# Token-major outputs, the norm factor applied to z, and one PSUM accumulation for wo, in a chunked delta-rule attention layer

## The chip, the cores and the metric

The kernel runs on the 8 cores of one Trainium2 chip, one batch row per core, with no exchange between cores. The time is device microseconds of the slowest core. All arithmetic is float32. The engines are named as the profile names them: PE (TensorE), with its weight loads as PEld, DVE (VectorE), ACT (ScalarE), POOL (GpSimd), and SP, which only issues DMAs.

## The reference

One layer with a gated delta-rule attention (32 heads of 128, 256 tokens, width 256), a gated feed-forward, then a second feed-forward with ternary weights, with layer norms after both. What matters here is the attention's end:

```
q, k, v = silu(conv4(h @ wq)), silu(conv4(h @ wk)), silu(conv4(h @ wv))
g       = -exp(A_log) * softplus(h @ f_a @ f_b + dt_bias)
o       = delta rule over the tokens (state decayed by exp(g), corrected by beta * k (v - k S))
og      = o * sigmoid(h @ g_a @ g_b)
og      = og * rsqrt(mean(og * og, over the 128 of a head) + 1e-6)
x       = x + (og * onorm_w) @ wo          # summed over all 32 heads
```

## The kernel before

Sixteen steps, each with two heads. Two heads and two chunks of 128 tokens make four 128x128 blocks, the `CH` = 4 blocks of every tile of 512 columns. Inside a chunk the kernel builds the token-by-token products by halving: seven levels `pairs_level(0..6)` on PE (L393); after each level DVE scales q and k (`level_kq`, L989) and POOL scales the other k (`level`, L1204) and multiplies the decay totals (L1207). In step with these a triangular inverse grows level by level: `inverse_p` (L412 to L420), `inverse_xt` (L446 to L455), with `copy_low` and `one_minus_p` on DVE, `copy_xt` on ACT and `turn_x` on DVE (L1050) between them.

The work is a pipeline written out by hand: every engine has a function `slot(t, ...)` that lists its work in order for steps of different age: `f` = t+1 (front: projections, taps), `m` = t (middle: sums, level 0), `b` = t-1 (back: levels 1 to 6), `o` = t-2 (outp: state and outputs), `l` = t-3 (last: norm and wo). An engine takes its list strictly in order, and semaphores join the lists. After every fourth step (`ahead`) the slot also makes the decays of the next four steps, with `decay_*` on DVE and ACT and two table loads on ACT.

The end of a step, which the change touches: `gate` (PE, L467) and `gate_tanh` (ACT, L779) make the gate; `outputs` (PE, L520 and L522) makes o with the head's channels on the partitions and tokens along the columns; `gated_output` (DVE, L1076) makes `z_T` = (1 + tanh) o; `square_z` (ACT, L810) squares it; `z_sums` (PE, L532) sums the squares over the partitions with 16 small matmuls against ones; `output_squares` (DVE, L1083) adds the epsilon and `output_norms` (POOL, L1226) takes the power -1/2, giving one factor per token and head, `f_norm`. `scale_wo` (ACT, L816) multiplies wo by the norm's weight. `output_product(s, 0)` and `(s, 1)` (PE, L544) multiply z by wo for the first and the second head of the step, and after each `y_add` (DVE, L1060) adds the result times `f_norm` to `y_sb` in SBUF.

PE's order in a slot around this, with the step each item works on: `project(0)` f, `turn_k` o, `pairs_level(1)` b, `first_u` o, `z_sums` l, `inverse_p(1)` b, `first_state` o, `pairs_level(2)` b, `inverse_xt(1)` b, `output_product(l, 0)`, `state_k` o, `inverse_p(2)` b, `pairs_level(3)` b, `inverse_xt(2)` b, `second_u` o, `output_product(l, 1)`, `inverse_p(3)` b, `pairs_level(4)` b, `inverse_xt(3)` b, `outputs` o, `sums` m, `inverse_p(4)` b, `project(1)` f, `pairs_level(5)` b, and so on. POOL's order in the same time: `level(0)` and `level(1)` of b, `output_norms` l, then `level(2)` to `level(4)` of the same step.

An fp32 matmul stands as two PE instructions in the profile, each with its weight load; a PE transpose as one.

Of the kernel before, what the change touches and what calls it, by code (L numbers as in the profile page):

```python
# [20 lines left out]
P = 128  # L21
# [21 lines left out]
GAP = 8  # L43
# [57 lines left out]
def attention(nc, ins, ctx, bank, x_sb, y_sb, ident, n2w, powers, onorm, ffn_w):  # L101
# [83 lines left out]
    gate_th = sb("gate_th", [P, COLS])  # L185
    z_T = sb("z_T", [P, COLS])
    z_sq = sb("z_sq", [P, COLS])
    w_on = sb("w_on", [P, 2, D])
# [3 lines left out]
    PJ, AB, PB, XB, XTB, MB = bank[0:2], bank[2], bank[4], bank[5], bank[3], bank[6:8]  # L192
# [29 lines left out]
    ssq_mm, f_arg_ready, f_ready = sem("ssq_mm"), sem("f_arg_ready"), sem("f_ready")  # L222
    wo_scaled, y_mm, y_added = sem("wo_scaled"), sem("y_mm"), sem("y_added")
# [28 lines left out]
    with nc.Block() as block:  # L252
        @block.sync
        def _(sp):
# [37 lines left out]
            for s in range(2, STEPS + 2):  # L292
# [9 lines left out]
                if 3 < s:  # L302
                    sp.wait_ge(wo_scaled, s - 3)
                    load_wo(s - 2)
# [3 lines left out]
        def _(pe):  # L308
# [34 lines left out]
            def sums(s):  # L343
# [6 lines left out]
                need(pe, y_added, 2 * (s - 2))  # L350
# [73 lines left out]
            def inverse_x(s):  # L424

                pe.wait_ge(p_ready, COPIED_LEVELS * s + LOW)
                for n in range(CH):
                    mm = pe.matmul(XB[0:HALF, n * BLK:(n + 1) * BLK], X[:, s % 2, 1, n * P:n * P + HALF],
                                   IP_high[:, n * HALF:n * HALF + BLK], start=True, stop=True)
                mm.then_inc(x_mm, 1)  # L430
# [29 lines left out]
            def gate(s):  # L460
# [5 lines left out]
                for e in range(2):  # L466
                    mm = pe.matmul(PJ[1][:, e * S:(e + 1) * S], g_b[:, s % 2, e * HD:(e + 1) * HD], gaT[:, :],  # L467
                                   start=True, stop=True)
# [44 lines left out]
            def outputs(s):  # L513
# [5 lines left out]
                for n in range(CH):  # L519
                    mm = pe.matmul(MB[0][:, chunk(n)], u_tok[:, n, :], BT[:, last, chunk(n)], start=True, stop=(n % 2 == 0))  # L520
                    if n % 2:
                        mm = pe.matmul(MB[0][:, chunk(n)], state[:, n // 2, :], kq[:, last, 1, chunk(n)],  # L522
# [3 lines left out]
            def z_sums(s):  # L526

                pe.wait_ge(ssq_ready, s + 1)
                pe.wait_ge(k_ready, capped(s + 2))
                for n in range(CH):  # L530
                    for b, rows in enumerate(blocks):
                        mm = pe.matmul(MB[1][rows, n * GAP:(n + 1) * GAP], block_cols(z_sq, n, b), ones[:, :],  # L532
                                       start=True, stop=True)
                mm.then_inc(ssq_mm, 1)

            def output_product(s, i):

                if i == 0:
                    pe.wait_ge(wo_scaled, s + 1)
                    pe.wait_ge(f_arg_ready, s + 1)  # L540
                else:
                    pe.wait_ge(y_added, 2 * s + 1)
                for n in range(2):
                    mm = pe.matmul(MB[1][:, n * D:(n + 1) * D], z_T[:, chunk(2 * i + n)], w_on[:, i, :],  # L544
                                   start=True, stop=True)
                mm.then_inc(y_mm, 1)

            def slot(t, front, middle, back, outp, last, ahead):
# [16 lines left out]
                if last:  # L565
                    z_sums(l)
# [7 lines left out]
                if last:  # L574
                    output_product(l, 0)
# [8 lines left out]
                if last:  # L584
                    output_product(l, 1)
# [8 lines left out]
                if back:  # L594
                    inverse_p(4, b)
                if front:
# [52 lines left out]
        def _(act):  # L649
# [74 lines left out]
            def copy_x(s):  # L724
# [3 lines left out]
                               XB[0:HALF, 0:CH * BLK].rearrange("p (n i) -> p n i", n=CH), ACT.Copy).then_inc(x_high, 1)  # L728
# [46 lines left out]
            def gate_tanh(s):  # L775
# [3 lines left out]
                act.activation(gate_th[:, :], PJ[1][:, :], ACT.Tanh, scale=0.5).then_inc(gate_ready, 1)  # L779
# [26 lines left out]
            def square_z(s):  # L806
# [3 lines left out]
                act.activation(z_sq[:, :], z_T[:, :], ACT.Square).then_inc(ssq_ready, 1)  # L810

            def scale_wo(s):

                act.wait_ge(wo_in[s % 2], 16 * (s // 2 + 1))
                need(act, y_mm, 2 * s)
# [691 lines left out]
```

## Time and profile before

| what | value |
|---|---|
| timed runs (3) | median 588.44 us, 587.09 to 589.41 |
| profiled execution, slowest core (2): span from first to last instruction | 585.9 us |
| spans of the eight cores | 567.5 to 585.9 us |
| mean granted TensorE clock of core 2 | 0.921 |
| busy: PE / DVE / ACT / POOL | 493.1 / 394.5 / 288.8 / 234.6 us |
| DMA: mean 51 GB/s; instruction queue of PE | 90 packets, 1.47 MB |

Of the profiled execution the profile gives the span alone, so what lies around it is read from the timed runs. The granted clock is 1 at full speed (2.4 GHz) and 0.5 at the lower of the two levels (1.2 GHz); values between are means over a stretch. Matmuls overlap in PE's pipeline, so a group's cost is read from the start of one group to the start of the next, not from its duration. "issue" as the reason of a wait means that the engine waited for nothing that the profile shows.

### The profile page before, as it was taken

What the parts mean: (1) busy time and instruction counts of PE and PEld (TensorE: products, weight loads), DVE (VectorE), ACT (ScalarE), POOL (GpSimd) and SP (SyncE); (2) the same over time, 40 slices, a digit from 0 to 9 for tenths busy, and PEclk for the clock granted to TensorE, in tenths of its full rate; (3) what the DMA queues carried; (4) which work ended last, traced back from release to release, by engine and by line L of the source; (5) the groups of instructions that cost most, each with busy time, mean ns of one, the idle gap of its engine ahead of it and who ended that gap; (6) DMA issues with size and microseconds to landing.
All of it is one profiled execution on the core that took longest, in us unless ns stands there. A gap on an engine that the chain in (4) does not pass through costs nothing. (4 is left out here: it accounts for less than half of the span.)

```text
span 585.9 us, 26471 instructions; the slowest of 8 cores (567.5 to 585.9 us)
## 1 busy us (share of the span) xinstructions
PE 493.1 (84%) x11364; PEld 405.2 (69%) x11364; DVE 394.5 (67%) x1026; ACT 288.8 (49%) x703; POOL 234.6 (40%) x320
## 2 busy tenths in 40 slices
PE   2757899988798989879989897999899979776975
PEld 1535678777587877767878776777787767655863
DVE  3558677977587869776877796778697756223334
ACT  3622456674355457744545577545455644421110
POOL 3013555354365542545446435364545645210000
PEclk9969698999999989899999998799899989676988
DMA  7974022002020101020201010102000000000000
GB/s 177 305 206 146 5 66 71 15 22 102 21 65 21 67 22 65 22 95 12 82 21 67 22 65 22 56 13 84 20 13 23 4 22 3 2 1 1 1 0 18
DMA packets 17636, 30.00 MB, mean 51 GB/s; under 512 B 4016, under 2 KB 13808, under 8 KB 17520
## 3 DMA queue, kind: packets, MB, share of 16 engines
q1 hardware_dynamic: 17520, 28.31, 15.6%
q8 instruction: 90, 1.47, 1.1%
q14 instruction: 26, 0.21, 0.1%
HBM read 28.04 MB, written 0.26 MB: 48 GB/s over the span
## 5 line engine op out<-in xcount | busy, mean ns | idle before, releaser
L1204 POOL TENSOR_TENSOR ksuf<-ksuf,totals 128x256 f32<-128x256 f32 x96 | 67.8, 706 | 191.4 <-PE bank L393 191.4
L942 DVE SCALAR_TENSOR_TENSOR conv<-bank,conv_all,conv 128x253 f32<-128x253 f32 (+2 forms) x288 | 124.5, 474 | 15.0 <-ACT conv L689 7.4
L339 PE MATMUL bank<-hT,w_qkv 128*128 128x256 f32 x384 | 103.6, 417 | 12.5 <-DVE conv L942 12.5
L339 PEld LDWEIGHTS bank<-hT,w_qkv 128*128 128x128 f32 x384 | 74.5, 204 | 25.3 <-DVE conv L942 8.0
L989 DVE TENSOR_TENSOR kq<-kq,totals 128x512 f32<-128x512 f32 x96 | 74.5, 776 | 14.6 <-PE bank L393 14.6
L393 PE MATMUL bank<-kq,ksuf 128*32 128x32 f32 (+2 forms) x2944 | 68.7, 207 | 7.9 <-issue 5.6
L393 PEld LDWEIGHTS bank<-kq,ksuf 128*32 128x32 f32 (+1 forms) x2944 | 52.8, 117 | 25.4 <-issue 19.4
L689 ACT ACTIVATE conv<-bank,conv_all 128x256 f32<-128x256 f32 x96 | 40.0, 471 | 52.1 <-PE bank L339 51.7
L1008 DVE COPY_PREDICATED low<-masks_low,bank 128x128 f32<-128x128 int32 x80 | 27.9, 349 | 24.7 <-PE bank L393 24.5
L446 PE MATMUL bank<-X_low,IP_low 32*32 32x16 f32 x2048 | 32.0, 182 | 13.1 <-issue 9.2
L734 ACT ACTIVATE X_low<-bank 128x64 f32<-128x64 f32 x64 | 14.3, 224 | 57.5 <-PE bank L446 57.3
L412 PE MATMUL bank<-X_low,low 32*32 32x16 f32 x2048 | 30.5, 183 | 12.9 <-DVE X_low L1050 6.8
L412 PEld LDWEIGHTS bank<-X_low,low 32*32 32x32 f32 x2048 | 23.9, 110 | 21.8 <-issue 15.2
L1207 POOL TENSOR_TENSOR totals<-totals 128x128 f32<-128x128 f32 (+4 forms) x80 | 38.8, 486 | 0.0
L446 PEld LDWEIGHTS bank<-X_low,IP_low 32*32 32x32 f32 x2048 | 25.2, 109 | 18.9 <-issue 14.2
L544 PE MATMUL bank<-w_on,z_T 128*128 128x256 f32 x128 | 37.0, 414 | 1.4 <-DVE y_sb L1060 1.0
L1204 POOL TENSOR_TENSOR ksuf<-ksuf,decay 128x256 f32<-128x256 f32 x16 | 19.6, 1223 | 41.0 <-DVE kq L989 38.9
L1060 DVE SCALAR_TENSOR_TENSOR y_sb<-bank,f_norm,y_sb 128x256 f32<-128x256 f32 x64 | 27.8, 476 | 9.0 <-PE bank L544 8.8
L1213 POOL TENSOR_TENSOR kq<-ksuf,decay 128x512 f32<-128x512 f32 x16 | 20.3, 1269 | 28.9 <-ACT ksuf L705 28.9
L1050 DVE STREAM_TRANSPOSE X_low<-X_low 128x128 f32<-128x128 f32 x64 | 19.6, 307 | 16.3 <-ACT X_low L734 15.6
L720 ACT ACTIVATE X<-X_low 32x256 f32<-32x256 f32 x64 | 26.5, 414 | 1.9 <-DVE X_low L1050 1.0
L520 PE MATMUL bank<-high,u_tok 128*128 128x128 f32 x128 | 25.8, 333 | 1.8 <-issue 1.8
(156 smaller groups left out, 994.9 us busy)
## 6 DMA issues: line engine op xcount, KB each, us to landing
w_qkv<-in_w_qkv SPq DMA_DIRECT2D x16, 768.0 KB, 4.4
w_o<-in_wo SPq DMA_DIRECT2D x16, 256.0 KB, 2.7
w<-in_w SPq DMA_DIRECT2D x3, 1024.0 KB, 12.8
f_b<-in_f_b SPq DMA_DIRECT2D x4, 512.0 KB, 7.7
g_b<-in_g_b SPq DMA_DIRECT2D x16, 128.0 KB, 2.2
gate_T<-in_gate SPq DMA_DIRECT2D x1, 704.0 KB, 15.9
up_T<-in_up SPq DMA_DIRECT2D x1, 704.0 KB, 8.8
down_T<-in_down SPq DMA_DIRECT2D x1, 640.0 KB, 8.7
```

Of the source, the lines that this page charges most:

```text
L339: mm = pe.matmul(PJ[i % 2][:, e * S:(e + 1) * S], w_qkv[:, s % 2, i, k, e * HD:(e + 1) * HD], hT[:, k, :], start=(k == 0), stop=(k == KD - 1))
L393: mm = pe.matmul(ab_view(l)[c:c + w, :, n, into], ksuf[:, s % 2, n * P + c:n * P + c + w], rhs[:, :, :, 1, :], start=True, stop=True)
L412: mm = pe.matmul(PB[rows, n * HB:(n + 1) * HB], low[rows, l, n * BLK:(n + 1) * BLK], halves(X_low[rows, s % 2, 0, n * BLK:(n + 1) * BLK], ...
L446: mm = pe.matmul(XTB[rows, n * HB:(n + 1) * HB], IP_low[rows, l - 1, n * BLK:(n + 1) * BLK], halves(X_low[rows, s % 2, 1, n * BLK:(n + 1) ...
L544: mm = pe.matmul(MB[1][:, n * D:(n + 1) * D], z_T[:, chunk(2 * i + n)], w_on[:, i, :], start=True, stop=True)
L689: op = act.activation(conv[:, i, e * S:(e + 1) * S], PJ[i % 2][:, e * S:(e + 1) * S], ACT.Copy, scale=conv_all[:, i, head, TAPS - 1:TAPS])
L942: op = dve.scalar_tensor_tensor(out=acc, in0=PJ[i % 2][:, e * S:(e + 1) * S - back], scalar=conv_all[:, i, head, TAPS - 1 - back:TAPS - ba ...
L989: dve.tensor_tensor(view, view, tot.unsqueeze(1).unsqueeze(3).to_broadcast([P, 2, r, m]), ALU.mult).then_inc(kq_up, 1)
L1008: dve.copy_predicated(out, mask, src).then_inc(b_ready, 1)
L1060: op = dve.scalar_tensor_tensor(out=y, in0=MB[1][:, n * D:(n + 1) * D], scalar=f_norm[:, 2 * i + n:2 * i + n + 1], in1=y, op0=ALU.mult, op ...
L1204: pool.tensor_tensor(view, view, right.unsqueeze(2).to_broadcast([P, right.shape[1], m]), ALU.mult).then_inc(ks_up, 1)
L1207: pool.tensor_tensor(total(s, l + 1), tot[:, :, 0], tot[:, :, 1], ALU.mult).then_inc(total_up, 1)
```

## The change

z is made token-major. In `outputs` the two operands of each matmul change places, so tokens are on the partitions; `gate` swaps its operands too, and `gate_tanh` writes the columns in the matching order. `square_z` now sums along the row with the ACT accumulator, so PE's `z_sums` goes. POOL, after taking the power, multiplies z by the factor (`scale_z`). PE turns the scaled z back with four transposes (`turn_z`), ACT copies it to SBUF and multiplies by the norm's weight on the way (`copy_z`), so `scale_wo` goes. All steps' wo products accumulate in one PSUM bank, `YB`, which starts from x by a matmul with the identity; `y_add` goes, and one copy at the end brings `YB` to `y_sb`. `XB` moves into a free part of bank 4 to free that bank.

The diff, cut to its core:

```diff
-    PJ, AB, PB, XB, XTB, MB = bank[0:2], bank[2], bank[4], bank[5], bank[3], bank[6:8]
+    PJ, AB, PB, XTB, YB, MB = bank[0:2], bank[2], bank[4], bank[3], bank[5], bank[6:8]
+    XB = PB[0:HALF, CH * HALF:CH * (HALF + BLK)]
 # SP
-                    sp.wait_ge(wo_scaled, s - 3)
+                    sp.wait_ge(y_mm, s - 3)
                     load_wo(s - 2)
 # PE, sums
-                need(pe, y_added, 2 * (s - 2))
+                need(pe, zT_ready, s - 2)
 # PE, gate
-                for e in range(2):
-                    mm = pe.matmul(PJ[1][:, e * S:(e + 1) * S], g_b[:, s % 2, e * HD:(e + 1) * HD], gaT[:, :],
+                for c in range(TILES):
+                    mm = pe.matmul(PJ[1][:, c * 2 * HD:(c + 1) * 2 * HD], gaT[:, chunk(c)], g_b[:, s % 2, :],
 # PE, outputs
-                    mm = pe.matmul(MB[0][:, chunk(n)], u_tok[:, n, :], BT[:, last, chunk(n)], start=True, stop=(n % 2 == 0))
+                    mm = pe.matmul(MB[0][:, chunk(n)], BT[:, last, chunk(n)], u_tok[:, n, :], start=True, stop=(n % 2 == 0))
...
-            def z_sums(s):
-                pe.wait_ge(ssq_ready, s + 1)
+            def turn_z(s):
+                pe.wait_ge(z_scaled, s + 1)
                 pe.wait_ge(k_ready, capped(s + 2))
                 for n in range(CH):
-                    for b, rows in enumerate(blocks):
-                        mm = pe.matmul(MB[1][rows, n * GAP:(n + 1) * GAP], block_cols(z_sq, n, b), ones[:, :],
-                                       start=True, stop=True)
-                mm.then_inc(ssq_mm, 1)
-            def output_product(s, i):
...
+                    mm = pe.transpose(MB[1][:, chunk(n)], z_norm[:, n, :], ident[:, :])
+                mm.then_inc(z_turned, 1)
+            def output_product(s):
+                pe.wait_ge(zT_ready, s + 1)
+                pe.wait_ge(wo_in[s % 2], 16 * (s // 2 + 1))
+                if s == 0:
+                    pe.matmul(YB[:, :], ident[:, :], x_sb[:, :, :].rearrange("p c d -> p (c d)"), start=True, stop=False)
+                for e in range(2):
+                    for c in range(TILES):
+                        mm = pe.matmul(YB[:, c * D:(c + 1) * D], z_T[:, chunk(2 * e + c)], w_o[:, s % 2, e, :],
+                                       start=False, stop=(s == STEPS - 1 and e == 1 and c == 1))
                 mm.then_inc(y_mm, 1)
 # PE, slot
                 if outp:
                     first_u(o)
-                if last:
-                    z_sums(l)
...
                     inverse_xt(1, b)
-                if last:
-                    output_product(l, 0)
...
                     second_u(o)
                 if last:
-                    output_product(l, 1)
+                    turn_z(l)
...
                     inverse_p(4, b)
+                if last:
+                    output_product(l)
                 if front:
                     project(1, f)
 # ACT
-                act.activation(z_sq[:, :], z_T[:, :], ACT.Square).then_inc(ssq_ready, 1)
-            def scale_wo(s):
...
+                for n in range(CH):
+                    op = act.activation(z_junk[:, n, :], z[:, s % 2, n, :], ACT.Square, accum_out=z_ssq[:, n:n + 1])
+                op.then_inc(ssq_ready, 1)
+            def copy_z(s):
+                act.wait_ge(z_turned, s + 1)
+                need(act, y_mm, s)
+                act.activation(z_T[:, :], MB[1][:, :], ACT.Copy, scale=onorm[:, :]).then_inc(zT_ready, 1)
 # ACT, slot
-                if outp:
-                    scale_wo(o)
...
                     copy_u1(b)
+                if outp:
+                    copy_z(o)
                 if front:
                     silu(0, f)
 # DVE: y_add goes from its two places; output_squares moves from behind decay_soft(0) to ahead of copy_low(1)
...
+            dve.wait_ge(y_mm, STEPS)
+            dve.tensor_copy(y_sb[:, :, :], YB[:, :].rearrange("p (c d) -> p c d", c=TILES)).then_inc(y_done, 1)
 # POOL
+            def scale_z(s):
+                pool.wait_ge(f_ready, s + 1)
+                need(pool, z_turned, s)
+                pool.tensor_tensor(z_norm[:, :, :], z[:, s % 2, :, :], f_norm[:, :].unsqueeze(2).to_broadcast([P, CH, HD]),
+                                   ALU.mult).then_inc(z_scaled, 1)
...
                 if last:
                     output_norms(l)
+                    scale_z(l)
```

## Rows read from the trace of the kernel before

**Rows 1.** The page, part 1: busy us (share of the span) xinstructions of each engine.

```profile
PE 493.1 (84%) x11364; PEld 405.2 (69%) x11364; DVE 394.5 (67%) x1026; ACT 288.8 (49%) x703; POOL 234.6 (40%) x320
```

**Rows 2.** Windows: stretch, us, PE busy us (instructions), granted clock, DMA share, GB/s.

```profile
300.00:330.00 30.00, 27.88 (x804) 1.00 0.13 44
360.00:390.00 30.00, 27.00 (x667) 0.83 0.13 42
```

**Rows 3.** Timeline of PE, step 9 (steady): start us, us, what, count.

```profile
318.81 0.46 PE L393 MATMUL bank<-kq,ksuf 128*32 128x32 f32 x32
...
319.84 0.44 PE L532 MATMUL bank<-ones,z_sq 128*32 128x8 f32 x32
320.21 0.44 PE L412 MATMUL bank<-X_low,low 32*32 32x16 f32 x32
...
321.98 1.13 PE L544 MATMUL bank<-w_on,z_T 128*128 128x256 f32 x4
322.95 0.61 PE L502 MATMUL bank<-state,kq 128*128 128x128 f32 x4
...
323.86 0.46 PE L393 MATMUL bank<-kq,ksuf 128*32 128x32 f32 x32
...
325.32 1.03 PE L544 MATMUL bank<-w_on,z_T 128*128 128x256 f32 x4
326.28 0.44 PE L412 MATMUL bank<-X_low,low 32*32 32x16 f32 x32
```

**Rows 4.** Timeline of PE, step 1, which has no output work beside it.

```profile
80.97 0.46 PE L393 MATMUL bank<-kq,ksuf 128*32 128x32 f32 x32
...
85.36 0.46 PE L393 MATMUL bank<-kq,ksuf 128*32 128x32 f32 x32
...
87.15 0.20 PE L412 MATMUL bank<-X_low,low 32*32 32x16 f32 x2 [0.32 <-DVE X_low L1050]
```

**Rows 5.** Groups by line: busy us, mean ns | idle before, releaser.

```profile
L369 PE MATMUL bank<-ident,v_silu 128*128 128x128 f32 x64 | 10.4, 286 | 0.0
L1213 POOL TENSOR_TENSOR kq<-ksuf,decay 128x512 f32<-128x512 f32 x16 | 20.3, 1269 | 28.9 <-ACT ksuf L705 28.9
L1060 DVE SCALAR_TENSOR_TENSOR y_sb<-bank,f_norm,y_sb 128x256 f32<-128x256 f32 x64 | 27.8, 476 | 9.0 <-PE bank L544 8.8 <-issue 0.2
L816 ACT ACTIVATE w_on<-w_o,onorm 128x512 f32<-128x512 f32 x16 | 11.6, 727 | 0.6 <-PE bank L544 0.5
```

**Rows 6.** Timeline of POOL in the steady step.

```profile
319.39 0.75 POOL L1204 TENSOR_TENSOR ksuf<-ksuf,totals 128x256 f32<-128x256 f32 x1 [1.45 <-PE bank L393]
...
320.91 1.00 POOL L1226 TENSOR_TENSOR f_norm<-f_arg,powers 128x4 f32<-128x4 f32 x1
321.88 0.66 POOL L1204 TENSOR_TENSOR ksuf<-ksuf,totals 128x256 f32<-128x256 f32 x1
```

**Rows 7.** Timeline of DVE in the steady step.

```profile
319.59 1.10 DVE L989 TENSOR_TENSOR kq<-kq,totals 128x512 f32<-128x512 f32 x1
...
322.62 0.72 DVE L989 TENSOR_TENSOR kq<-kq,totals 128x512 f32<-128x512 f32 x1
...
325.75 0.30 DVE L1050 STREAM_TRANSPOSE X_low<-X_low 128x128 f32<-128x128 f32 x1
```

**Rows 8.** The chain that ended last: start us, us, what.

```profile
529.51 0.92 ACT f_sq L1381 x4
```

**Rows 9.** Timeline of PE, step 10, whose decays were just made.

```profile
360.33 0.44 PE L412 MATMUL bank<-X_low,low 32*32 32x16 f32 x32 [1.46 <-DVE X_low L1050]
```

**Rows 10.** Timeline of ACT in step 10.

```profile
358.32 1.28 ACT L681 ACT_TABLE_LOAD   x1
```

**Rows 11.** Timeline of SP's DMA issues.

```profile
330.28 0.38 SPq L265 DMA_DIRECT2D w_o<-in_wo  x1
```

**Rows 12.** The page, part 6: DMA issues, KB each, median us from issue to landing.

```profile
w_qkv<-in_w_qkv SPq DMA_DIRECT2D x16, 768.0 KB, 4.4
```

**Rows 13.** Waits of PE: us in total, times, longest us.

```profile
PE bank L446 <- issue: 9.2, 12, 1.9
```

## Prediction before the run

> **What bounds the kernel now.** I read the busy times first. PE is busy for 84% of the span, POOL for 40% [rows 1]. In a stretch at full clock PE works 27.88 of 30 us, in one with a granted clock of 0.83 it works 27.00 [rows 2]. So the sixteen steps are paced by PE's own list, and a change gains only if it takes time out of that list, or out of a chain that PE waits for. I then read one steady step (9) instruction by instruction. Three moments mark it: PE starts level 1 (`pairs_level(1)`) at 318.81, level 3 at 323.86 and `inverse_p(3)` at 326.28 [rows 3]. From 318.81 to 326.28, 7.47 us, PE has no idle time there. Into that time the kernel put the output work of an older step: `z_sums` from 319.84 to 320.21, 0.37 us; `output_product` 0 from 321.98 to 322.95, 0.97 us; `output_product` 1 from 325.32 to 326.28, 0.96 us [rows 3]. What the stretch costs without them can be read too: step 1 runs when no step has outputs yet, and takes 80.97 to 85.36 to 87.15, so 4.39 and 1.79 us, 6.18 in all [rows 4]. Taking 2.30 us of PE work away gives back only 1.29. The rest is a chain level by level through DVE and POOL, and PE's output work is now its filling.
>
> **The change part by part.**
>
> *PE's list.* `z_sums` goes: −0.37 us. `turn_z` comes: four 128x128 transposes, 10.4 us for sixteen steps of `turn_v` [rows 5], so 0.65 us. The two products become one of the same eight instructions: 0.97 + 0.96 = 1.93 us, but they leave the filled stretch and stand between `inverse_p(4)` and `project(1)`, where PE has no wait to put them into. Swapping the operands in `gate` and `outputs` keeps counts and shapes: nothing. PE's own sum is +0.28 us per step; what matters is that 1.93 us is added in full behind the stretch, and how much of it the stretch gives back.
>
> *Level 1 to level 3.* PE's own work there falls by 0.37 + 0.97 us. But POOL gets `scale_z` between `output_norms` and level 2 of the same step. POOL's list now: level 1 at 319.39, the power at 320.91 for 1.00 us, level 2 directly behind it at 321.88 for 0.66 [rows 6]. It is a tight list; `f_arg` coming earlier on DVE gains nothing, as the power has to wait for POOL's level 1. `scale_z` is not in this trace; the nearest row is POOL's 128x512 product of two f32 tiles, 1269 ns [rows 5]. It can't be much below that, as 256 columns take 0.66 [rows 6]. So `scale_z` runs from 321.88 to 323.15 and level 2 ends at 323.81 at the earliest; level 3 on PE waits for it and starts near 323.87, where it starts today: all 1.34 us removed there become a wait. The upper bound adds DVE's `level_kq(2)`, queued at 322.62 for 0.72 us [rows 7] and so in the middle of `scale_z`. DVE's `level_kq(1)` took 1.10 us beside a POOL product [rows 7], 0.38 more than 0.72, so such pairs don't run freely together. If `level_kq(2)` waits for `scale_z` and then goes ahead of POOL's level 2 (or behind it), level 3 starts at 323.15 + 0.72 + 0.66 = 324.53. Bounds per step: no POOL wait at all, 4.39 us as in step 1 (−0.66 against 5.05); POOL without a clash +0.01; with it +0.67. I take the upper one, as `level_kq(1)` is the nearest row.
>
> The Trainium skill (SBUF — State Buffer, "SBUF: two separate sides") says of this pair that a DVE operation with two SBUF inputs and a GpSimd operation that reads SBUF take the shared ports as an exclusive lock for a whole instruction. By that rule it is +0.67, and a reading in which they share freely gives +0.01; the 1.10 us agrees with the rule in direction, though it lengthened by less than a whole POOL instruction.
>
> *Level 3 to `inverse_p(3)`.* Today 2.42 us; without product 1 and with `turn_z`, 2.42 − 0.96 + 0.65 = 2.11. The DVE chain (`level_kq(3)`, `copy_low(3)`, `turn_x(2)`) ended at 325.75 + 0.30 = 326.05 [rows 7], 2.19 after level 3; in step 1 `inverse_p(3)` came after 1.79 [rows 4]. So 2.11 to 2.19: −0.27.
>
> *DVE and ACT.* DVE loses `y_add`, 27.8 us in 64 instructions [rows 5]. It isn't what PE waits for in a steady step, so that buys nothing here. ACT loses `scale_wo` (727 ns [rows 5]) and gains `copy_z`, one 128x512 pass that I price the same. One square becomes four with sums; two such of 256 columns with their sum reads took 0.92 us [rows 8], so four of 128 take 0.9 to 1.8 in place of about 0.6. ACT has room before `copy_xt(6)`, whose reader `first_u` comes only after level 1. `copy_z` stands before `silu(0)`, `squares` and `copy_xt(3)`; what waits behind these (`turn_x(3)`, then `inverse_p(4)`) is over 2 us later on PE. Cost: nothing; without that cover up to 1 us a step.
>
> *Steps 2, 6 and 10* follow the slots that make the decays. There `inverse_p(3)` waits 1.46 us for `turn_x(2)` [rows 9], held by ACT's decays and a table load of 1.28 us [rows 10]. Nothing in the change shortens that list, so the stretch gives back nothing and the product is added whole: +1.93 to +2.3 (`first_u` a little later through the squares); I take 2.0.
>
> *Queues.* SP's `load_wo` now waits for `y_mm` of the combined product, not for `wo_scaled`; behind it in SP's queue stand the next `load_qkv`, `load_fb` and `load_gb`. Today w_o for step 9 goes out at 330.28 [rows 11]; the new wait ends near 332, before `project(1)`, and the w_qkv load behind it, 4.4 us to landing [rows 12], is used by `project(0)` over ten us later. Nothing; if it were late, `project(0)` would stall.
>
> *The end.* After the last z: four squares, `f_arg`, power, `scale_z`, transposes, copy, product, copy of the bank, one after another, in place of squares, sums, two products with two `y_add`. By the prices above +2 to +3 us, of which about 2 come back in the last two slots, where the products and `y_add` leave the path. I take +1. At the start `y_sb` = x goes from DVE to one PE matmul: nothing.
>
> *The sum.* A steady step: +0.67 − 0.27 + 1.93 = 2.33. PE's idle with no visible cause (issue) also falls into the stretch, 9.2 us in all before one line, L446 [rows 13], and a wait for POOL will hide part; I take off 0.4: 1.9. Eleven such steps: 20.9. Three of the other kind: 6.0. End: 1. More PE idle should bring some more time at the lower of the two clock levels (1.2 for 2.4 GHz): 2, an estimate between 0 and 10, as the stretch with 0.83 lacks 5.1 us of full clock in its 30 [rows 2], and two more such would be 10. Together +29.9 on the span of 585.9 gives 615.8. The three timed runs lie 1.2 to 3.5 us above that span (median 588.44, so 2.5): **618 us**.
>
> **The rivals.** *The chain through POOL is not what ends last* (a cheaper `scale_z`, or level 3 waiting for DVE only): −0.66 − 0.31 + 1.93 = +0.96 per steady step; with 0.3 off for hidden idle, 11 x 0.66 + 3 x 1.9 + 1 = 14, so 602. *Clash and clock both bad*: 11 x 2.33 + 3 x 2.3 + 2 + 10 = 45, so 633. *Faster, by instruction supply*: PE's waits named issue stand mostly among the tiny matmuls, with 9.2 us before L446 alone [rows 13]; the change takes 64 PE instructions per step out of just there and adds eight, and the new waits let the supply catch up. If such waits, up to about 2 us a step, vanish altogether, and POOL isn't last, a step changes by 0.96 − 2 = −1, and the result is 588 − 11 + 5 = 582 or a little less; the point of turn is 0.96 us of issue waits saved per step. Against it: these waits come in the groups that stay (levels, inverses, sums). The Trainium skill (Runtime: NRT & Kernel Launch, "Instruction fetch mechanics") calls the cost of passing from one block of instructions to the next mostly hidden; by that this rival would gain nothing, and the 9.2 us disagrees with it. *Nothing moves*: if the product hid in a wait before `project(1)` that I overlook, 588.
>
> **How the numbers follow.** Chances: the forecast 0.56, POOL not last 0.20, clash and clock 0.11, faster by supply 0.08, no change 0.05. The first three make 600 to 634, and faster and no change are left out. Within 0.5% is about what a measurement of this kernel can tell from no change. So faster 0.08, same 0.05, slower 0.87.
>
> **What would show it.** Right: in a steady step PE idles over 1 us before level 3 (L393) with POOL's level 2 (behind `scale_z`) or DVE's `level_kq(2)` as releaser; `level_kq(2)` grows to 1.0 us or more; level 1 to `inverse_p(3)` takes 7.4 to 8.0 us still; the product stands whole, 1.9 us, before `project(1)`; steps last about 2 us longer. Wrong: level 3 starting within 4.6 us of level 1, `scale_z` under 0.8 us, or issue waits cut by half.

## The result and the profile after

The changed kernel takes 610.54 us (median of 4 runs, 607.07 to 617.27) against 588.16 us before: a ratio of 1.034 (95% interval 1.029 to 1.038), 22.4 us slower. The forecast was 618 us, range 600 to 634, with 0.87 on slower. The ratios and the "runs compared" below leave out executions with a slower die or over 1.5% above the fastest of their kernel, here the one of 617.27 us, so 1.034 isn't the ratio of the two medians (1.038). That execution is also the profiled one, so prices below are taken from stretches at full clock, and rows from core 2 (span 596.3 us), the core of the rows before.

**PE's step 9.** Timeline of PE in the changed kernel, core 2: start us, us, what, count, and idle before with its releaser. It answers to [rows 3].

```profile
316.43 0.46 PE L396 MATMUL bank<-kq,ksuf 128*32 128x32 f32 x32
...
321.82 0.46 PE L396 MATMUL bank<-kq,ksuf 128*32 128x32 f32 x32 [0.83 <-DVE kq L992]
...
323.26 1.06 PE L534 MATMUL bank<-ident,z_norm 128*128 128x128 f32 x4
324.25 0.62 PE L415 MATMUL bank<-X_low,low 32*32 32x16 f32 x32
...
330.58 0.44 PE L415 MATMUL bank<-X_low,low 32*32 32x16 f32 x32
330.95 1.99 PE L545 MATMUL bank<-w_o,z_T 128*128 128x256 f32 x8
332.78 1.89 PE L342 MATMUL bank<-hT,w_qkv 128*128 128x256 f32 x8
```

Level 1 starts at 316.43 and level 3 at 321.82, 5.39 us later against 5.05 in [rows 3], with an idle of 0.83 that was not there. The product stands whole (330.95) between `inverse_p(4)` (330.58) and `project(1)` (332.78): 2.20 us where 0.37 was, as the same two groups in the kernel before show (timeline of PE, step 9, core 2):

```profile
332.57 0.44 PE L412 MATMUL bank<-X_low,low 32*32 32x16 f32 x32
332.94 1.99 PE L339 MATMUL bank<-hT,w_qkv 128*128 128x256 f32 x8
```

**POOL and DVE in the same step**, answering to [rows 6, 7]: timelines of POOL and DVE, core 2.

```profile
318.53 1.00 POOL L1210 TENSOR_TENSOR f_norm<-f_arg,powers 128x4 f32<-128x4 f32 x1
319.61 1.04 POOL L1216 TENSOR_TENSOR z_norm<-z,f_norm 128x512 f32<-128x512 f32 x1
320.61 1.11 POOL L1188 TENSOR_TENSOR ksuf<-ksuf,totals 128x256 f32<-128x256 f32 x1
...
320.12 1.08 DVE L992 TENSOR_TENSOR kq<-kq,totals 128x512 f32<-128x512 f32 x1
```

`scale_z` takes 1.04 us; beside it `level_kq(2)` (L992) grows from 0.72 to 1.08 and POOL's level 2 from 0.66 to 1.11. The profile names `level_kq(2)` as releaser of level 3, but that ends at 321.20, and POOL's level 2 ends at 321.72, 0.10 before level 3 starts.

**Waits, new instructions and clock**, core 2: the wait list of PE (us in total, times, longest); group by line of the new instruction on POOL (busy us, mean ns | idle before); windows of the step (stretch, us, busy us and instructions of PE, PEld, DVE, ACT and POOL, granted clock, DMA share, GB/s).

```profile
PE bank L396 <- DVE kq L992: 12.3, 13, 1.0
```

```profile
L1216 POOL TENSOR_TENSOR z_norm<-z,f_norm 128x512 f32<-128x512 f32 x16 | 17.2, 1073 | 1.3
```

```profile
319.00:321.80 2.80, 1.83 (x90) 1.43 (x77) 2.07 (x5) 1.54 (x6) 2.72 (x4) 1.00 0.00 0
321.80:324.30 2.50, 2.48 (x76) 2.10 (x80) 1.11 (x3) 0.61 (x2) 1.51 (x3) 0.73 0.02 7
324.30:331.00 6.70, 6.29 (x238) 5.72 (x237) 3.04 (x7) 3.90 (x9) 3.36 (x4) 0.59 0.01 2
```

The level 3 wait comes in 13 steps, up to 1.0 us. Before it the granted clock stands at 1.00; behind it at 0.73 and then 0.59, so part of that time runs at 1.2 GHz, and the same 32 matmuls of `inverse_p(3)` take 0.62 in place of 0.44. Over the runs compared, the mean of all cores' clock is 0.885, against 0.923 for the kernel before.

**One table for all kernels.** Three stretches of a steady step (median over all cores of those at full clock; the first is counted from the end of level 1's matmuls, 0.46 after their start, as in the expectations below). "Issue" is PE's idle named issue, mean of the eight cores of the profiled execution (e3 and e7, where a wait for POOL is also named issue, are left out). "In load" is the part of PE's gaps (over 0.2 us, between 100 and 500 us) that end 1.9 to 2.9 us after the start of a 16 KB packet of the instruction queue which itself starts during a transfer of weights. Clock and span are means over cores and runs compared.

| kernel | level 1 to 3 | level 3 to `inverse_p(3)` | `inverse_p(4)` to `project(1)` | issue | in load | clock | span of a core |
|---|---|---|---|---|---|---|---|
| before | 4.59 | 2.42 | 0.37 | 26.8 | 4.2 | 0.923 | 578 to 581 |
| changed | 4.92 | 1.84 | 2.20 | 14.3 | 0 | 0.885 | 601.5 |
| e1 norms later | 3.93 | 2.77 | 2.20 | 17.6 | 0.1 | 0.897 | 597.4 |
| e2 product in halves | 4.92 | 2.72 | 0.37 | 35.8 | 23.0 | 0.912 | 599.5 |
| e12 both | 4.45 | 2.89 | 0.37 | 30.8 | 22.6 | 0.907 | 597.6 |
| e4 both, loads late | 4.45 | 2.92 | 0.37 | 20.0 | 1.6 | 0.921 | 578.9 |
| e5 halves, loads late | 4.92 | 2.74 | 0.37 | 20.1 | 1.3 | 0.928 | 575.2 |
| e6 changed, loads early | 4.92 | 1.84 | 2.20 | 29.0 | 18.9 | 0.872 | 626.1 |
| e10 changed, wait filled | 4.92 | 1.84 | 2.20 | 22.2 | 0.5 | 0.915 | 599.1 |

### The profile page after: what moved, and what is told of

Same layout as the page of the kernel before. It is cut to its first block and busy times, and to the rows that moved or that the text cites. A ratio compares the mean times of both kernels' runs of the same rounds, so it can differ in the third digit from the quotient of the medians.

```text
span 615.5 us, 25611 instructions; the slowest of 8 cores (596.3 to 615.5 us)
## 1 busy us (share of the span) xinstructions
PE 524.8 (85%) x10918; PEld 434.7 (71%) x10918; DVE 373.9 (61%) x962; ACT 298.0 (48%) x815; POOL 261.8 (43%) x336
## 5 line engine op out<-in xcount | busy, mean ns | idle before, releaser
L1188 POOL TENSOR_TENSOR ksuf<-ksuf,totals 128x256 f32<-128x256 f32 x96 | 80.8, 841 | 194.9 <-PE bank L396 194.9
L342 PE MATMUL bank<-hT,w_qkv 128*128 128x256 f32 x384 | 100.2, 406 | 12.5 <-DVE conv L945 12.5
L992 DVE TENSOR_TENSOR kq<-kq,totals 128x512 f32<-128x512 f32 x96 | 77.6, 808 | 49.7 <-PE bank L396 49.5
L415 PE MATMUL bank<-X_low,low 32*32 32x16 f32 x2048 | 33.1, 190 | 11.1 <-DVE X_low L1053 5.3
L415 PEld LDWEIGHTS bank<-X_low,low 32*32 32x32 f32 x2048 | 26.6, 119 | 21.3 <-issue 13.8
L545 PE MATMUL bank<-w_o,z_T 128*128 128x256 f32 x128 | 38.8, 454 | 2.9 <-issue 2.2
L1188 POOL TENSOR_TENSOR ksuf<-ksuf,decay 128x256 f32<-128x256 f32 x16 | 19.6, 1224 | 42.0 <-DVE kq L992 39.0
L1191 POOL TENSOR_TENSOR totals<-totals 128x128 f32<-128x128 f32 (+4 forms) x80 | 35.9, 448 | 0.0
L545 PEld LDWEIGHTS bank<-w_o,z_T 128*128 128x128 f32 x128 | 27.3, 224 | 8.3 <-issue 2.9
L523 PE MATMUL bank<-u_tok,high 128*128 128x128 f32 x128 | 32.2, 397 | 0.0
L1019 DVE SCALAR_TENSOR_TENSOR IP_low<-bank,eye_low 128x64 f32<-128x64 f32 x64 | 13.9, 217 | 25.5 <-PE bank L415 25.3
## 6 DMA issues: line engine op xcount, KB each, us to landing
w<-in_w SPq DMA_DIRECT2D x3, 1024.0 KB, 13.3
```

What stands on the lines that cost most here:

```text
L342: mm = pe.matmul(PJ[i % 2][:, e * S:(e + 1) * S], w_qkv[:, s % 2, i, k, e * HD:(e + 1) * HD], hT[:, k, :], start=(k == 0), stop=(k == KD - 1))
L415: mm = pe.matmul(PB[rows, n * HB:(n + 1) * HB], low[rows, l, n * BLK:(n + 1) * BLK], halves(X_low[rows, s % 2, 0, n * BLK:(n + 1) * BLK], ...
L523: mm = pe.matmul(MB[0][:, chunk(n)], BT[:, last, chunk(n)], u_tok[:, n, :], start=True, stop=(n % 2 == 0))
L545: mm = pe.matmul(YB[:, c * D:(c + 1) * D], z_T[:, chunk(2 * e + c)], w_o[:, s % 2, e, :], start=False, stop=(s == STEPS - 1 and e == 1 and ...
L992: dve.tensor_tensor(view, view, tot.unsqueeze(1).unsqueeze(3).to_broadcast([P, 2, r, m]), ALU.mult).then_inc(kq_up, 1)
L1188: pool.tensor_tensor(view, view, right.unsqueeze(2).to_broadcast([P, right.shape[1], m]), ALU.mult).then_inc(ks_up, 1)
```

## The experiments

**e3: is POOL's row what level 3 waits for?** `scale_z` is issued twice.

```diff
                 need(pool, z_turned, s)
+                pool.tensor_tensor(z_dup[:, :, :], z[:, s % 2, :, :], f_norm[:, :].unsqueeze(2).to_broadcast([P, CH, HD]), ALU.mult)
                 pool.tensor_tensor(z_norm[:, :, :], z[:, s % 2, :, :], ...
```

> In the changed kernel scale_z is issued twice, the first time into a tile that nobody reads. Theory (POOL's row is last before level 3): level 1 to level 3 grows by one scale_z, 4.92 to about 5.9 to 6.0, in some 14 steps: +13 to +16 us, 622 to 626. Rival (DVE's level_kq(2) is last, and POOL has slack): at most +0.3 a step, 607 to 613.

Measured: 623.42 us, ratio 1.068 (1.058 to 1.078). Timelines of DVE, POOL and PE in its step 9, core 2:

```profile
332.86 1.08 DVE L993 TENSOR_TENSOR kq<-kq,totals 128x512 f32<-128x512 f32 x1
...
333.35 1.49 POOL L1219 TENSOR_TENSOR z_norm<-z,f_norm 128x512 f32<-128x512 f32 x1
334.80 0.66 POOL L1189 TENSOR_TENSOR ksuf<-ksuf,totals 128x256 f32<-128x256 f32 x1
...
335.56 0.66 PE L397 MATMUL bank<-kq,ksuf 128*32 128x32 f32 x32 [1.83 <-issue]
```

Level 3 starts 0.10 after POOL's level 2 again, and level 1 to 3 grows to 5.92 us. One `scale_z` on POOL is one microsecond on PE. `level_kq(2)` ran between the two products here and ended at 333.94, 1.62 before level 3: POOL is last, whatever releaser the profile names.

**e1: take `scale_z` out of that row.** Norm and scaling of a step go behind POOL's level 2.

```diff
                 if outp:
                     level(2, o)
+                if 3 < t:
+                    output_norms(t - 4)
+                    scale_z(t - 4)
+                if outp:
                     level(3, o)
...
-                if last:
-                    output_norms(l)
-                    scale_z(l)
```

> One part of the changed kernel is moved on POOL: output_norms and scale_z of a step run one place later, behind POOL's level 2 instead of ahead of it. Theory (POOL's row of power, scale_z, level 2 is what level 3 on PE waits for): level 1 to level 3 falls from 4.92 us to about 4.0 in a steady step, at most 0.3 of it is lost again before inverse_p(3), as turn_z now comes from a later scale_z; 0.6 to 0.9 us for each of some 14 steps, so 609 goes to about 599 (596 to 602). Rival (DVE's level_kq(2), which the profile names as releaser, is last): level 1 to level 3 stays within 0.2 of 4.92, time 607 to 611. Second rival (turn_z, now late, becomes the wait): level 3 to inverse_p(3) grows from 1.84 to 2.7 or more, time 605 to 612.

Measured: 609.24 us, ratio 1.033 (1.021 to 1.045). Timelines of PE and POOL, step 9, core 2:

```profile
320.63 0.46 PE L396 MATMUL bank<-kq,ksuf 128*32 128x32 f32 x32
...
325.12 0.46 PE L396 MATMUL bank<-kq,ksuf 128*32 128x32 f32 x32
...
325.92 1.37 POOL L1216 TENSOR_TENSOR z_norm<-z,f_norm 128x512 f32<-128x512 f32 x1
...
327.34 0.66 PE L534 MATMUL bank<-ident,z_norm 128*128 128x128 f32 x4 [0.65 <-POOL z_norm L1216]
327.93 0.44 PE L415 MATMUL bank<-X_low,low 32*32 32x16 f32 x32
```

The first theory's stretch came out (3.93, expected about 4.0; with level 1's 0.46 it is the 4.39 of step 1 in [rows 4]), its time of 599 us didn't, as the second rival took it back: `turn_z` waits 0.65 for the later `scale_z`, and level 3 to `inverse_p(3)` grows to 2.77. Of 0.99 us saved, 0.93 return a few matmuls on.

**e2 and e12: put the product back into the stretch**, alone (e2) and with e1's move (e12). The product runs one step later, four matmuls in each of its old places; w_o comes one step later too, so that SP does not wait for itself.

```diff
                     inverse_xt(1, b)
+                if 3 < t:
+                    output_product(t - 4, (0,))
...
                     second_u(o)
+                if 3 < t:
+                    output_product(t - 4, (1,))
                 if last:
                     turn_z(l)
...
-                if last:
-                    output_product(l)
 # SP
-                if 3 < s:
-                    sp.wait_ge(y_mm, s - 3)
-                    load_wo(s - 2)
+                if 4 < s:
+                    sp.wait_ge(y_mm, s - 4)
+                    load_wo(s - 3)
```

> In the changed kernel the output product is put back, as two halves of four matmuls, in the two places where it stood before, one step later, with y still accumulated in one bank and POOL's order as in the changed kernel. Theory (the product is added whole behind the stretch; the stretch has a wait of 0.8 to 1 us before level 3 to put half of it into): inverse_p(4) to project(1) falls from 2.20 to about 0.4; level 1 to level 3 stays within 0.2 of 4.92; level 3 to inverse_p(3) grows from 1.84 to about 2.8. Net -0.8 to -1.0 us for each of some 14 steps, and less idle on PE: 609 goes to 592 to 599. Rival (PE's own sum decides, place is indifferent): 606 to 611.

> Both moves together: product in two halves in the old places and POOL's output_norms and scale_z behind level 2. Theory: level 1 to level 3 about 4.9 (full of PE work, 3.95 + 0.97, no wait), or down to 4.6 where half 0 falls into what is left of the wait; level 3 to inverse_p(3) about 2.8; inverse_p(4) to project(1) 0.4; so a steady step is 0.2 to 0.5 us longer than before the change, and its time is 587 to 596. If the two add up as taken one by one (-10 and -13) it is 586. Rival (the loss sits in neither place, but in the lower clock or in ACT's four squares): 600 or more.

Measured: e2 608.87 us, ratio 1.038 (1.026 to 1.050); e12 610.49, ratio 1.042 (1.033 to 1.050). Every stretch did about what was expected (4.92, 2.72 and 0.37 in e2) and the clock came back to 0.912, yet the time did not move: both times lie where the rivals had them. But the rivals' reasons (PE's own sum decides; the clock or ACT's squares) are not it, as e4 and e5 show below. The gain went into a new wait. Timelines of PE and SP in e2, core 2, from `project(1)` in the slot whose loads include f_b, then two views of the DMA in 278.2 to 283.3 and 283.3 to 285.8 (queue, packets, MB, share of 16 engines):

```profile
281.67 0.92 PE L342 MATMUL bank<-hT,w_qkv 128*128 128x256 f32 x3
285.84 1.90 PE L342 MATMUL bank<-hT,w_qkv 128*128 128x256 f32 x5 [3.26 <-issue]
...
277.00 0.38 SPq L268 DMA_DIRECT2D w_o<-in_wo  x1
277.42 0.47 SPq L262 DMA_DIRECT2D w_qkv<-in_w_qkv  x1
```

```profile
q1 hardware_dynamic: 647, 1.65, 88.7%
...
q1 hardware_dynamic: 44, 0.04, 4.4%
q8 instruction: 1, 0.02, 2.4%
```

`project(1)` stops after three of its eight instructions for 3.26 us; all its operands are there. For 5.1 us the weights fill 89% of the DMA engines and no instruction packet moves; the last one started at 277.64, the next starts at 283.48, as the weights end, and PE goes on 2.4 us later. SP issues these loads when the product is done. With the product moved up they went out at 277.00, 4.7 us before `project(1)`, ahead of the dense small matmuls of `outputs` and `sums`; in the changed kernel they went out together with it:

```profile
275.82 0.38 SPq L268 DMA_DIRECT2D w_o<-in_wo  x1
```

(timeline of SP, changed kernel, core 2; `project(1)` of that slot starts at 275.63).

**e4, e5 and e6: only the loads are moved.** e4 is e12 and e5 is e2, with SP's loads held until `inverse_p(4)`; e6 is the changed kernel, its computing untouched, with SP's loads sent behind `second_u`.

```diff
 # e4, e5
                     sp.wait_ge(y_mm, s - 4)
+                    if s < STEPS + 2:
+                        sp.wait_ge(p_mm, PRODUCT_LEVELS * (s - 2) + 4)
                     load_wo(s - 3)
 # e6, against the changed kernel
-                if 3 < s:
-                    sp.wait_ge(y_mm, s - 3)
-                    load_wo(s - 2)
+                if 4 < s:
+                    sp.wait_ge(y_mm, s - 4)
+                    sp.wait_ge(u1_mm, s - 2)
+                    load_wo(s - 3)
```

> The kernel with both moves, and one wait more on SP: the step's loads (w_o, the next w_qkv, f_b, g_b) are issued when inverse_p(4) is done, ahead of project(1), as in the changed kernel, and no longer at the end of the product's second half, ahead of the dense small matmuls. Theory (the moves saved their time, and the loads, now started some 5 us earlier, held up the fetch of PE's instructions: 22.6 us of PE stalls per core end at a fetch that lies in a load, against 0 in the changed kernel): such stalls fall to below 4 us, project(1) to project(2) in step 7 falls from 8.2 us to about 2.9, time 610 to 586 to 594. Rival (the stalls have nothing to do with the loads): project(1) to project(2) as before, 606 to 612.

> The same wait on SP in the kernel that only puts the product back in two halves (POOL's order as in the changed kernel). Theory: stalls at fetches inside a load fall from 23 us to below 4; a steady step keeps 4.92 and 2.72 us for the stretch and 0.37 before project(1), so it is 0.2 to 0.3 us longer than with both moves: 590 to 597. Rival (loads don't matter): 606 to 611.

> The changed kernel with its computing untouched; only the loads of a step are issued some 5 us earlier (after second_u, with w_o one step behind). Theory (loads ahead of the dense small matmuls hold up the fetch of PE's instructions): stalls that end at a fetch inside a load grow from 0 to 10 to 20 us, in part hidden by the whole product before project(1): 609 goes to 615 to 628. Rival (place of the loads is indifferent, the stalls came with the two halves): 606 to 612.

Measured: e4 591.13 us, ratio 1.002 (0.998 to 1.007); e5 586.82, ratio 0.989 (0.982 to 0.996); e6 640.03, ratio 1.082 (1.075 to 1.090). Timelines of PE and SP in e5, core 2, at the same place of the program as e2's rows:

```profile
270.79 0.92 PE L344 MATMUL bank<-hT,w_qkv 128*128 128x256 f32 x3
271.98 1.35 PE L344 MATMUL bank<-hT,w_qkv 128*128 128x256 f32 x5 [0.28 <-issue]
...
270.76 0.38 SPq L268 DMA_DIRECT2D w_o<-in_wo  x1
```

The same fourth instruction of `project(1)` waits 0.28 in place of 3.26 us, as its packet went ahead of the loads: it started at 269.79, 1.00 before `project(1)`, and in e2 1.81 behind its start. The wait list of PE in e6, core 2, shows the reverse, with `sums` as the victim (L360, L364); the changed kernel's line for L363 stands behind it:

```profile
PE bank L364 <- issue: 6.9, 6, 2.3
...
PE bank L360 <- issue: 6.2, 4, 2.3
```

```profile
PE bank L363 <- issue: 3.2, 3, 1.2
```

Gaps that end at a fetch inside a load: 22.6 to 1.6 us and 23.0 to 1.3 where the loads were held, 0 to 18.9 where they were sent ahead. The place of the loads is the cause. e6 lost more than expected (640 against 615 to 628): besides those 18.9 us its clock fell from 0.885 to 0.872.

**e11, e9 and e8: what is left of the gain.** e11 is e5 once more. e9 is the kernel before with e5's wait on SP; e8 is e5 with f_b loaded in two halves, in two slots.

```diff
 # e9, against the kernel before
                     sp.wait_ge(wo_scaled, s - 3)
+                    if s < STEPS + 2:
+                        sp.wait_ge(p_mm, PRODUCT_LEVELS * (s - 2) + 4)
 # e8, against e5
-                if s % GROUP == 2 and s < STEPS - GROUP + 2:
-                    sp.wait_ge(g_mm, GROUP * (s // GROUP + 1))
-                    load_fb(s // GROUP + 1)
+                g, k = divmod(s - 2, GROUP)
+                if k < 2 and g < STEPS // GROUP - 1:
+                    sp.wait_ge(g_mm, GROUP * (g + 1))
+                    load_fb(g + 1, 2 * k, 2)
```

> The kernel with the product in two halves and late loads once more, unchanged, since its ratio of 0.989 rests on three comparable runs, and the same kernel with f_b's load parted gave 0.997. If the smaller ratio was real, 0.985 to 0.993; if it was scatter of the slowest of eight cores, 0.993 to 1.000, and the place of the product and of the loads then gives back the loss and no more.

> The kernel before the change, with one wait more on SP: loads of a step go out when inverse_p(4) is done, as in the kernel with the product in two halves and late loads, which took 587 where before took 590. It tells how much of that gain is the place of the loads alone. By the 4.2 us of stalls per core that end at a fetch inside a load in the kernel before: at most -4 us, 584 to 590. Rival (the late place is as bad for this kernel, whose w_o waits for another event): 588 to 595.

> The kernel with the product in two halves and late loads, and the load of f_b (512 KB, in one slot of four beside the others) parted into two of 256 KB, in two slots. In the slot with f_b the loads last some 8 us against 5 in the others, and project(1) to project(2) of step 7 still takes 3.5 to 5.8 us against 2.9. Theory: step 7 falls to about 3 us; three such slots, -1 to -2 us each: 3 to 5 us below the kernel with f_b whole, so a ratio to before of 0.980 to 0.987. Rival (fetches come through behind the shorter loads as late as before): 0.987 to 0.993.

Measured: e11 586.11 us, ratio 0.988 (0.982 to 0.995); e9 587.34, ratio 0.998 (0.993 to 1.002); e8 587.45, ratio 0.997 (0.993 to 1.001). The place of the loads gives the kernel before nothing that can be told from no change, so the loads' place alone doesn't explain e5's gain, though the intervals of e5 and e9 overlap. Parting f_b left step 7's `project(1)` to `project(2)` at 3.2 to 6.1 us and gave nothing; e8's ratio lies outside the ranges of its theory and of its rival. e5, e11 and e8 take nearly the same time; their ratios differ mostly by the kernel before, which took 587 to 592 us beside them. So the version with the product in halves and late loads is ahead of the changed kernel by about 4%, and of the kernel before by about 1% in e5 and e11; e8's interval (0.993 to 1.001) leaves open how much of that 1% is real.

**e7: POOL's part alone**, in the kernel before: a 128x512 product behind the power, into a tile nobody reads.

```diff
                 pool.tensor_tensor(f_norm[:, :], f_arg[:, :], powers[:, 1, 0:CH], ALU.pow).then_inc(f_ready, 1)
+                pool.wait_ge(f_ready, s + 1)
+                pool.tensor_tensor(z_dup[:, :, :], z_zero[:, :, :], powers[:, 0, 0:CH].unsqueeze(2).to_broadcast([P, CH, HD]), ALU.mult)
```

> The kernel before the change, with one instruction more: POOL multiplies a 128x512 tile behind the power of output_norms, into a tile that nobody reads; all else as it was. It is the POOL part of the change alone. Theory of the prediction (+0.67 us from level 1 to level 3, POOL's level 2 waits for level_kq(2) as well): 4.59 goes to 5.2 or 5.3, +7 to +10 us. What the changed kernel shows (4.92): +0.33 in some 14 steps, +4 to +5 us, 590 to 593. If the longer wait lets PE's instruction fetch catch up, less than that: 586 to 590.

Measured: 589.35 us, ratio 1.003 (0.998 to 1.008). Timelines of POOL, DVE and PE, core 2:

```profile
320.13 1.04 POOL L1231 TENSOR_TENSOR z_dup<-z_zero,powers 128x512 f32<-128x512 f32 x1
...
320.78 0.94 DVE L992 TENSOR_TENSOR kq<-kq,totals 128x512 f32<-128x512 f32 x1
321.13 1.12 POOL L1207 TENSOR_TENSOR ksuf<-ksuf,totals 128x256 f32<-128x256 f32 x1
...
322.35 0.46 PE L396 MATMUL bank<-kq,ksuf 128*32 128x32 f32 x32 [0.27 <-issue]
```

Level 1 to 3 is 4.93 us, as in the changed kernel: +0.34, half of the forecast's +0.67, and `level_kq(2)` again ends 0.55 behind the dummy product (321.72 against 321.17). Even this costs nothing that can be told: 0.34 in eleven steady steps would be some 4 us, of which level 3 to `inverse_p(3)` gives a little back (2.37 in place of 2.42), and the interval is 6 us wide. The product halves still stood in the wait (0.27 us of idle are left), and the clock did not fall (0.930 against 0.921 for the kernel before beside it). POOL's longer row alone is not what lost 22 us.

**e10: does the clock carry the rest?** In the changed kernel two products of a zero tile (256 and 128 columns) fill PE's wait ahead of level 3.

```diff
                     inverse_p(2, b)
+                    if l > 0:
+                        fill()
                     pairs_level(3, b)
```

> The changed kernel, with two extra products of a zero tile (256 and 128 columns, about 0.7 us by the rate of the output product) put into PE's wait ahead of level 3; they add zero to y. Nothing gets shorter and one PE wait is filled. Theory (part of the loss is TensorE's lower clock, which follows the new idle of PE there): level 1 to level 3 stays at 4.92 us, the mean granted clock rises from about 0.885 to above 0.90, and 609 goes to 597 to 605. Rival (the lower clock is set elsewhere, or PE's idle does not matter): clock 0.88 to 0.89, 607 to 612. Third case (the filling takes time from the instruction fetch that the wait had hidden): clock up, but stalls named issue up too, 606 to 614.

Measured: 606.65 us, ratio 1.033 (1.026 to 1.040). Timeline of PE and a window behind the wait, step 9, core 2:

```profile
324.06 0.92 PE L554 MATMUL bank<-hT,z_fill 128*128 128x256 f32 x4
325.16 0.46 PE L398 MATMUL bank<-kq,ksuf 128*32 128x32 f32 x32 [0.18 <-issue]
...
326.47 0.60 PE L536 MATMUL bank<-ident,z_norm 128*128 128x128 f32 x4
327.00 0.77 PE L417 MATMUL bank<-X_low,low 32*32 32x16 f32 x32
```

```profile
327.00:333.00 6.00, 4.84 (x239) 4.29 (x239) 4.39 (x10) 4.36 (x10) 3.45 (x5) 1.00 0.02 5
```

The clock behind the wait is 1.00 in place of 0.59, and 0.915 in the mean in place of 0.885: the idle ahead of level 3 is what lowered it. But the mean span fell only from 601.5 to 599.1 us, as PE's issue idle rose from 14.3 to 22.2. That is the third case. That the wait had given the instruction fetch time to catch up fits it, but so does a PE that runs through its instructions sooner at the higher clock; no run parts the two.

## Why the prediction was right, and where it was not

The direction and the two main mechanisms (the product added whole, POOL last before level 3) held. That the sum came so near is in part luck: terms that were too large and terms that were too small cancel.

- *The product added whole before `project(1)`*: forecast +1.93, measured 2.20 − 0.37 = +1.83. That its place is what lost the time is shown by the changed kernel against e5: the loads go out within 0.2 us of the start of `project(1)` in both, the product moves back, and the loss is gone (601.5 us of span against 575.2). e2 to e5 and e12 to e4 show why the move alone, with the loads early, did not give it back. e5 holds every other part of the change (ACT's four squares, `copy_z`, the end), so these together cost nothing on balance.
- *Level 1 to 3*: the mechanism held. POOL's level 2, behind `scale_z` and `level_kq(2)`, is last (e1, e3), and the three don't run freely together. The size was off: +0.33 in place of +0.67. From level 1 I had put level 2's end at 3.07 + 1.27 + 0.72 + 0.66 = 5.72; it came at 3.18 + 1.04 + 0.55 + 0.52 = 5.29, and PE starts 0.10 behind that. Two terms failed. `scale_z` takes 1.04, not 1.27, less than twice the 0.66 of 256 columns. And in the queue (1.07 in place of 1.38) I took each waiting instruction at its full duration behind the one before, but a part of that duration passes beside it. `level_kq(2)`, recorded from 320.12, ends at 321.20, 0.55 after `scale_z` (320.65), and level 2, recorded from 320.61, ends 0.52 after that. The Trainium skill (SBUF — State Buffer, "SBUF: two separate sides") calls the ports that the two engines share an exclusive lock for a whole instruction; these rows agree with it in their order, one after the other.
- *Level 3 to `inverse_p(3)`*: forecast −0.27, measured 1.84 − 2.42 = −0.58. Two steps failed. `turn_z` was taken at 0.65, a duration; from its start to the next group's it is 0.53 (e10's rows above, at full clock), so −0.96 + 0.53 = −0.43. And "PE has no idle time there" was not quite so: before, `inverse_xt(2)` follows level 3 after 0.54 us, as `one_minus_p(2)` on DVE, which it waits for, is only done at 324.26. Now it follows after 0.39, as DVE finishes `one_minus_p(2)` while level 3 waits for POOL: that is the other −0.15. Timelines of DVE and PE (before, core 2):

```profile
324.05 0.21 DVE L1016 SCALAR_TENSOR_TENSOR IP_low<-bank,eye_low 128x64 f32<-128x64 f32 x1
...
324.40 0.44 PE L446 MATMUL bank<-X_low,IP_low 32*32 32x16 f32 x32
...
324.51 1.12 DVE L989 TENSOR_TENSOR kq<-kq,totals 128x512 f32<-128x512 f32 x1
```

  The DVE chain whose end I took as the upper bound (2.19 after level 3) moved for the same reason. Before, `level_kq(3)` comes behind `one_minus_p(2)` and the residual (L1067) and starts (324.51) after POOL's product (324.44); now it starts ahead of POOL and takes 0.69 us in place of 1.12. That DVE lost `y_add` is not the cause: in e5's step 3, where level 3 doesn't wait for POOL, there is no `y_add` either, and `level_kq(3)` is again behind POOL and takes 1.15. Timelines of DVE and POOL (after, core 2), then of PE, POOL and DVE (e5, step 3, core 2):

```profile
322.34 0.69 DVE L992 TENSOR_TENSOR kq<-kq,totals 128x512 f32<-128x512 f32 x1 [0.69 <-PE bank L396]
...
322.39 1.15 POOL L1188 TENSOR_TENSOR ksuf<-ksuf,totals 128x256 f32<-128x256 f32 x1 [0.42 <-PE bank L396]
```

```profile
148.39 0.46 PE L398 MATMUL bank<-kq,ksuf 128*32 128x32 f32 x32
...
148.97 0.64 POOL L1194 TENSOR_TENSOR ksuf<-ksuf,totals 128x256 f32<-128x256 f32 x1 [0.82 <-PE bank L398]
149.01 1.15 DVE L998 TENSOR_TENSOR kq<-kq,totals 128x512 f32<-128x512 f32 x1
```

- *Steps 2, 6 and 10*: forecast +2.0, measured +0.38 (5.71 to 6.09) − 0.3 (4.07 to a mean of 3.75, nearly all of it below full clock) + 1.83, so +1.9.
- *Issue*: I took 0.4 us off per step, 4.4 in all. PE's issue idle fell by 12.5 us (26.8 to 14.3). The rival "faster by instruction supply" was thus real in its size, 0.9 us a step (that the new wait let the supply catch up is argued, not shown), but had to be set against more than its point of turn (0.96), since the clock went the other way.
- *Clock*: forecast +2. The five stretches of a steady step (level 1 to 3, on to `inverse_p(3)`, to `inverse_p(4)`, to `project(1)`, to the next level 1) are on average 1.34 us longer per step, taken at any clock, than those of them at full clock, against 0.50 before: 0.84 x 14 = 12 us. The mean clock in the profiled execution was 0.879, not 0.885, so this is rather too much. e10, which brings 0.030 of the 0.038 of lost clock back, shows that the new idle ahead of level 3 causes most of it.
- *Queues*: "nothing" was right for the change (0 us in a load), but for a reason I didn't know: the loads happened to go out where PE's instructions are few and long.

The balance: 11 x (0.33 − 0.58 + 1.83) + 3 x 1.9 + 1 = 24.1 in place of 32.6; − 12.5 in place of − 4.4; + 12 in place of + 2. That is 23.6, against 22.4 measured and 29.9 forecast. The stretch terms were too large by 8.5; issue was too small by 8 and clock by 10, and these two cancelled. The three accounts may share some time, so that they add up so well is no proof of each. Of the end, the path was as forecast: from the last `outputs` to the next PE group behind the last product it takes 13.3 us in place of 10.5 (median of the cores), +2.8; what comes back of it was not taken apart.

The signs were mixed too. `level_kq(2)` grew past 1.0 us and the product stands whole, as named. PE's idle ahead of level 3 was 0.83 in step 9 and at most about 1, not over it, and level 1 to `inverse_p(3)` takes 5.38 + 1.84 = 7.22 us at full clock, below 7.4 (in step 9, behind whose wait the clock fell, 7.82). And issue waits were cut by 47%, close to the half that was to mean wrong.

## What to carry to other kernels

Work that fills a wait is free only where it stands; moved whole into a full stretch it costs its length, and the hole it leaves can cost the clock as well. A transfer's place is set by the wait in its queue: whoever moves the waited-for instruction moves the loads, and loads ahead of a dense run of small instructions can stop the engine that fetches them. Where the profile names one releaser and another engine ends 0.1 us before the start, lengthen one of the two and look, also at whether the other moved with it.

## What the hardware showed that was not expected

- PE stood 3.26 us (e2, core 2, above) in the middle of a group, with all operands there, because its instruction packet started only after 5.1 us of weight transfer. Per core such gaps came to 23.0 us in e2 and 1.3 in e5, which differ by one wait on SP. The Trainium skill (Runtime: NRT & Kernel Launch, "Instruction fetch mechanics") calls the cost of a block boundary mostly hidden; beside weight loads it was not.
- A filled wait gave the clock back and lost it to the instruction supply: in e10, filling 0.7 us of wait per step raised the clock (0.885 to 0.915) and the issue idle by 7.9 us, so that 2.4 us of span were left.
- Two engines in turn: over all cores of the changed kernel, where `level_kq` begins while a POOL product of L1188 or L1216 runs (358 times), it ends 0.55 us after that product's end (0.55 at the 10th and the 90th percentile as well), whatever its own recorded duration (0.88 to 1.10 at the same percentiles); where it began first, it took 0.69 and POOL's product ended 0.5 to 0.7 after it. Who starts first goes at full speed, and a recorded duration of the other is partly a wait.
